# Attention's last normalisation moved from VectorE to ScalarE, one head later

**Profile.** One profiled execution on the slowest core, in us unless ns is written; L12 is line 12 of the kernel. 1 busy time (PEld: TensorE's weight loads), 2 busy tenths in 40 slices (PEclk: granted clock), 3 DMA queues, 4 the chain that ended last, 5 costly groups with the idle time before them and its releaser, 6 DMA issues. The chain is left out here.

```text
span 2382.5 us, 50316 instructions
## 1 busy us (share of the span) xinstructions
PE 2248.0 (94%) x18445; PEld 1739.2 (73%) x18445; DVE 1836.7 (77%) x3890; ACT 985.5 (41%) x1095; POOL 262.8 (11%) x102
## 2 busy tenths in 40 slices
PE   8999999899999999999999999799994779999997
PEld 7888888544444444444888888688884779999987
DVE  5888887466666676667666666688886899999998
ACT  4444443300000000001555555200005999999994
POOL 0000000100000000000011111100000015554633
PEclk9999999899999999999999999899996999999998
DMA  6878876100000000101666656233323012221310
GB/s 186 251 244 254 257 244 188 42 10 19 9 18 9 9 18 9 45 0 33 199 197 193 203 186 211 66 91 100 103 88 112 15 59 64 64 82 31 105 37 19
DMA packets 240703, 242.42 MB, mean 102 GB/s; under 512 B 11878, under 2 KB 238504, under 8 KB 240552
## 3 DMA queue, kind: packets, MB, share of 16 engines
q1 hardware_dynamic: 240552, 240.47, 32.8%
HBM read 206.80 MB, written 33.62 MB: 101 GB/s over the span
## 5 line engine op out<-in xcount | busy, mean ns | idle before, releaser
L842 PE MATMUL ps<-S,hi 128*128 128x512 f32 x1984 | 703.9, 398 | 9.2 <-DVE lo L606 9.2
L1012 DVE SCALAR_TENSOR_TENSOR acc<-ps,node,acc 128x256 f32<-128x256 f32 x1024 | 443.6, 479 | 205.8 <-PE ps L1076 199.7
L844 PE MATMUL ps<-S,lo 128*128 128x256 f32 x2048 | 570.7, 281 | 0.0
L1496 PE MATMUL ps<-V,m_pos 128*128 128x130 f16 x4096 | 491.0, 220 | 64.1 <-DVE m_neg L1330 52.1
L1279 ACT ACTIVATE step<-s_bc,s_less 128x1024 int8<-128x1024 f32 x473 | 495.1, 1137 | 11.2 <-DVE m_neg L1330 11.2
L1498 PE MATMUL ps<-V,m_neg 128*128 128x130 f16 x4096 | 490.5, 221 | 0.0
L1496 PEld LDWEIGHTS ps<-V,m_pos 128*128 128x128 fp8e5 x4096 | 401.4, 98 | 77.0 <-DVE m_neg L1330 75.7
L842 PEld LDWEIGHTS ps<-S,hi 128*128 128x128 f32 x1984 | 373.9, 188 | 94.2 <-issue 5.7
L1498 PEld LDWEIGHTS ps<-V,m_neg 128*128 128x128 fp8e5 x4096 | 398.0, 97 | 0.0
L844 PEld LDWEIGHTS ps<-S,lo 128*128 128x128 f32 x2048 | 388.8, 190 | 2.9
L1076 PE MATMUL ps<-w2hi,HT_hi 128*128 128x512 f16 x1024 | 388.1, 379 | 0.0
(11 more groups left out here) (164 smaller groups left out, 1791.0 us busy)
## 6 DMA issues: line engine op xcount, KB each, us to landing
raw<-in_adj_t SPq DMA_DIRECT2D x256, 512.0 KB, 4.6
mask<-m SPq DMA_DIRECT2D x128, 128.0 KB, 2.9
raw<-mask SPq DMA_DIRECT2D x128, 128.0 KB, 2.0
M<-mask SPq DMA_DIRECT2D x32, 512.0 KB, 4.3
x<-xn SPq DMA_DIRECT2D x48, 256.0 KB, 5.4
w2raw<-in_w SPq DMA_DIRECT2D x32, 256.0 KB, 2.9
xr<-x SPq DMA_DIRECT2D x32, 256.0 KB, 4.3
s_bc<-s_rows SPq DMA_DIRECT2D x16, 512.0 KB, 4.2
```

Source lines behind the costliest of these rows:

```text
L842: pe.matmul(ps[:, bank, :], hi[:, k % RING, j, part], S[:, jt, :], start=go, stop=False)
L844: last = pe.matmul(ps[:, bank, 0:D], lo[:, k % RING, j, part], S[:, jt, 0:D], start=False, stop=False)
L1012: dve.scalar_tensor_tensor(acc[:, n], ps[:, n % 8, k * D:(k + 1) * D], node[:, n, ds(2 * q + k, 1)], acc[:, n], ALU.mult, ALU.add).then_in ...
L1496: pe.matmul(ps[:, t, 0:W2], m_pos[:, slot, t // 2, j, part].bitcast(F8), V[:, h, jt, 0].rearrange("p q f -> p (q f)"), start=go, stop=stop)
```

**Timings so far.**

| | before |
|---|---|
| median of 3 runs | 2383.99 us (2383.12 to 2384.46) |
| profiled execution: its time, its span | 2384.3 us, 2382.5 us |
| busy share: TensorE, VectorE, ScalarE, GpSimd | 94%, 77%, 41%, 11% |
| granted TensorE clock, mean over the span | 0.979 of full speed |

**Computes.**

```python
# --- layer 3, H = 4 heads, fo = 64 ---
Wh = einsum('nd,hdo->nho', x, W)
s_i = einsum('nho,ho->nh', Wh, a_src); s_j = einsum('nho,ho->nh', Wh, a_dst)
e = leaky_relu(s_i[:, None, :] + s_j[None, :, :], 0.2)
attention = softmax(where(mask, e, -inf), axis=1)
h_prime = einsum('ijh,jho->iho', attention, Wh).reshape(n, h * fo)
y = x + h_prime
out = (y - mean(y)) / sqrt(var(y) + eps)      # the normalisation in question
```

**Modification.**

`norm` moves from VectorE to ScalarE. VectorE computed `(x - mean) * r1` for each tile, four tiles after each of quads 6 and 7 of head 1. ScalarE now computes `r1 * x + off`, two tiles before the signs of each of quads 2 to 5 of head 2, and VectorE makes `off = -mean * r1` at the end of `root`. The store is issued in head 2 instead of head 1.

```diff
-    NORM = 2 * IT + 5
+    NORM = 2 * IT + 6
...
-                if h == 1 and b:
+                if h == 2 and b:
                     store(sp, b - 1)
...
+            def norm(b, tiles):                      # ScalarE
+                act.wait_ge(chain, (b + 1) * NORM)
+                for t in tiles:
+                    x = xblk[b % 2][:, t]
+                    act.activation(x, x, ACT.Identity, bias=off[:, t:t + 1], scale=r1[:, t:t + 1]).then_inc(normed, 1)
...
                     if h == 1 and b and k == ROOT_AT:
                         deviation(b - 1)
+                    if h == 2 and b and 2 <= k < 6:
+                        norm(b - 1, range(2 * k - 4, 2 * k - 2))
...
             deviation(nib - 1)
+            norm(nib - 1, range(IT))
...
                 c.step(dve.tensor_tensor(r1[:], r1[:], rs[:], ALU.mult))
-
-            def norm(b, tiles):                      # VectorE
-                dve.wait_ge(chain, (b + 1) * NORM)
-                for t in tiles:
-                    x = xblk[b % 2][:, t]
-                    dve.tensor_scalar(x, x, mv[:, t, 0:1], r1[:, t:t + 1], ALU.subtract, ALU.mult).then_inc(normed, 1)
+                c.join()
+                c.step(dve.scalar_tensor_tensor(off[:], mv[:, :, 0], -1.0, r1[:], ALU.mult, ALU.mult))
...
                     if h == 1 and b:
                         if k == 5:
                             root(b - 1)
-                        if k in (6, 7):
-                            norm(b - 1, range((k - 6) * 4, (k - 5) * 4))
...
             root(nib - 1)
-            norm(nib - 1, range(IT))
```

More of the change, by code:

```diff
@@ L1136, in stage_attend @@
     mv = net.take("mv3", [P, IT, 2], F32)
-    sd, rs, r1, rd = (net.take(name, [P, IT], F32) for name in ("sd3", "rs3", "r13", "rd3"))
+    sd, rs, r1, rd, off = (net.take(name, [P, IT], F32) for name in ("sd3", "rs3", "r13", "rd3", "off3"))
     assert net.at - net.arena <= net.AT_MASK
```

**Outcome.** The kernel needs nearly the same time, 0.26% less.

| | before | after |
|---|---|---|
| median of 10 runs | 2384.08 us (2383.12 to 2385.2) | 2377.78 us (2376.85 to 2378.58) |
| ratio to before, 95% interval | 1 | 0.9974 (0.9964 to 0.9983) |
| span of the profiled execution | 2382.5 us | 2375.4 us |

The change makes the kernel 6.3 us faster, a gain clear of the noise. Head 1, which the earlier trace rows shows with VectorE busy throughout, is the place. First before, head 3 and then head 1; then after, the same two heads.

A forecast was written before the change was run, and what follows sets the result against it. The prediction took TensorE, ScalarE and VectorE as close to balanced, with VectorE busy throughout head 1. Its sum was 2384.0 - 6.8 (three blocks) + 0.7 (tail) = 2377.9; it predicted 2378.0 us, between 2374.5 and 2383.5.

The forecast's parts named there:

- Head 1 is VectorE's, and 2.25 us net leave it in each block: Head 1: VectorE busy 33.39 of 33.70 us; 2.5 us of tiles leave, offset with wait adds some 0.25.
- Three blocks, 6.8 us: The three blocks with a successor: 2.25 us net each, 6.8 in all; head 1 stays above 30.80.
- ScalarE's tile costs about 0.35 us, 2.8 a block, and puts ScalarE only some 2 us behind its former place: Head 2: eight tiles of 256 columns at 0.35 us; the 2.58 us gap no longer holds them.
- It may run four quads ahead, so only the lead gets thinner: Head 2: ScalarE, about 2 us later, may run four quads ahead, so it should only have a thinner lead.
- The store, one head later, still ends before the next block is loaded: The store, issued one head later, still ends before head 3 loads the next block.
- The tail loses 0.7 us: Last block's tail: eight ScalarE tiles cost 0.2 us more, offset 0.25, one more handover 0.2; 0.7 us lost.
- Slower if ScalarE changed its function table around each group: ScalarE's tile groups: eight loads of 1.28 us a block, time near 2405 us; chance of over 0.2% slower 0.09.

**Why the prediction was right.**

The cause of the gain is the 2.5 us of normalisation tiles that left VectorE in head 1 of each block that has a successor: less the new offset, head 1 became 2.39 us shorter in each of three blocks, 7.18 us together, of which the tail gave 1.3 back; the gain was 6.3 us in all. With ScalarE's tiles left out of those blocks, so that three of four were stored without the last normalisation, head 1 took 31.31 us as it did with them (31.30, before 33.69), and the ratio to before was 0.9973 against 0.9974. With the tiles on VectorE but one head later, the ratio was 1.0: the 2.58 us that head 1 lost came back as 2.50 in head 2.

- *Head 1 is VectorE's, and 2.25 us net leave it in each block.* Right, and a little too low: 33.69 became 31.30, and the same 2.39 or 2.40 in the other two blocks. I had taken out 2.5 and put in 0.25 for the offset; the runs give 2.58 (33.69 less 31.11 with neither in the head) and 0.19 (31.30 less 31.11).
- *Three blocks, 6.8 us.* Aligned at the first head 1 with a normalisation, the time to the end of the last head fell from 347.74 (2367.69 less 2019.95) to 339.94 us (2359.22 less 2019.28), by 7.80: 7.18 in the three heads 1, and 0.62 in the other heads, which I had not foreseen (four of the heads 2 and 3 were 0.16 to 0.19 shorter, one 0.09 longer; see the last section).
- *ScalarE's tile costs about 0.35 us, 2.8 a block, and puts ScalarE only some 2 us behind its former place.* The size was wrong, and it came out well by a small margin. A tile lasted 0.584 us and took 0.49 of ScalarE's time (two took 0.98), 3.9 us a block rather than 2.8. From one root to the next ScalarE works 124.72 us without a gap (2140.09 to 2264.81), and the block takes 124.95. With every tile done twice, the block became 128.66 and the median 2389.44: of 11.8 us added in three blocks, 11.15 showed.
- *It may run four quads ahead, so only the lead gets thinner.* The time held, but the lead ran out: VectorE waited five times for a sign of ScalarE, 3.2 us in all, which it had not done before. That this cost next to nothing was luck: the waits fell just ahead of places where VectorE had waited for TensorE's sums, and those waits went from 7.4 us in six to 3.5 in one. The forecast had neither. As a reserve the lead swallowed 0.65 us of the 11.8 added.
- *The store, one head later, still ends before the next block is loaded.* Right: in the middle block its two halves were issued by 2182.2 us and landed within 3.6 us of their issue, and the load came at 2196.9.
- *The tail loses 0.7 us.* It lost 1.33, from the last row factor to the end 16.16 us against 14.83. The mis-sized term is again the tile: eight took 4.04 us on ScalarE where VectorE's took 2.67, 1.37 more rather than 0.2. The offset with its handover delayed the first tile by 0.19, rather than 0.45, and the last store landed 0.23 sooner after its issue.
- *Slower if ScalarE changed its function table around each group.* It did not: from some 1950 us on the trace has one load of 1.283 us, as before.

The sum came out right (predicted 2378.0, measured 2377.78) partly because two errors were opposite: the blocks gave 1.0 us more than forecast and the tail took 0.6 more.

The Trainium skill's page "ScalarE: Activation LUTs", in "What ACT_TABLE_LOAD costs", gives an activation as 186 ns, plus 93 for each of bias and scale that is read per partition, plus 0.833 ns a column, with consecutive ones overlapping by 93. An estimate by it is 585 ns for 256 columns with both, and 492 from one to the next; this trace agrees with 584 and 490. With it the ScalarE term would have been 3.9 us a block and the tail's near the measured one. The same page, in "Table sets: the hidden batching unit", says that cheap functions such as identity are in every table set; the single load here agrees.

**What to carry to other kernels.**

Move short work off the engine that is busy throughout a stretch only after adding up the receiver's work over a whole period, tile by tile at its own cost: here ScalarE's 124.72 us fitted under a block of 124.95, and as much again would have lost more than was won. Where the receiver runs ahead of the giver, put the work late enough that its operands exist when the receiver gets there; four quads too early cost 10 us a block. A chain of waits that runs through an engine without idle time does not prove that this engine is the limit: here it ran through ScalarE, and leaving out ScalarE's extra work, 3.7 us a block, won nothing. Such a run settles the question.

**What was not expected.**

The chain of waits of the changed kernel put ScalarE at 17% of the span and VectorE at 3%, yet relieving ScalarE of 3.7 us a block shortened neither head 1 nor the kernel. ScalarE's work and the block's time had come within 0.23 us of each other (124.72 and 124.95), and here the chain stayed on the engine that never idled.

The other surprise is GpSimd. Its one instruction, the sign over 1024 columns, is the same each time, but in the kernel before it takes anything from 3.7 to 11.75 us. In the changed kernel the longest ones in heads 2 and 3 were shorter, and in the middle block those heads took 30.55 to 30.57 us instead of 30.73. These are its timeline rows in head 2, first after the change, then without ScalarE's tiles (there two instructions in a row, and head 2 back at 30.73):

```profile
2191.11 8.96 POOL L1233 TENSOR_SCALAR step<-s_bc,s_less 128x1024 int8<-128x1024 f32 x1 [3.22 <-DVE m_neg L1339]
2200.39 3.70 POOL L1233 TENSOR_SCALAR step<-s_bc,s_less 128x1024 int8<-128x1024 f32 x1 [0.33 <-DVE m_neg L1339]
```

```profile
2193.31 15.42 POOL L1233 TENSOR_SCALAR step<-s_bc,s_less 128x1024 int8<-128x1024 f32 x2 [3.23 <-DVE m_neg L1341]
```

The same 30.56 or 30.57 us show in heads 2 and 3 with ScalarE's tiles in head 1, and in head 3 with the tiles doubled. The 0.17 us lie in one VectorE instruction, the first of the four masks after the sums have left PSUM: in head 3 of the middle block it took 0.65 us before and 0.48 after, the four together 1.83 and 1.67:

```profile
2239.87 1.83 DVE L1326 SCALAR_TENSOR_TENSOR m_pos<-step,pat,M 128x256 uint32<-128x256 uint32 x4
```

```profile
2234.14 1.67 DVE L1335 SCALAR_TENSOR_TENSOR m_pos<-step,pat,M 128x256 uint32<-128x256 uint32 x4
```

In all six kernels every head of 30.72 to 30.75 us has this mask at 0.63 to 0.65 us, and its last GpSimd sign starts 27.0 or 27.1 us after `u<-u,ab`; every head of 30.55 to 30.57 us has it at 0.48, and the sign starts at 24.5 or 24.6. The moved tiles are not needed for it: in the changed kernel head 3 of the very first block, ahead of any tile on ScalarE, already took 30.56 us (30.74 before). Whether the earlier GpSimd sign is the cause of the shorter mask or goes along with it was not tried.
